# Row maxima of two attention layers moved from one step ahead to two, with selects and preparation moved up and the low halves on GpSimd

## The edit

In layers 2 and 3 step p now issues scores(p), maxima(p+2), average(p-1) on TensorE, and VectorE works on maxima(p+2). The low half of layers 2 and 3 goes from VectorE to GpSimd, which also waits for the spread of step p+2 before it begins; the scatters of rows, until now sent one behind the other at the start of the layer, are sent in the steps of chunk 0 behind the low halves, two to a step in layer 2 and four in layer 3. The preparation of the next chunk and the selects move one step or more up, and select 2 uses the PSUM tile acc in place of misc, for which the turning of the outputs waits.

```diff
-        SELECT_AT = {0: 2, 1: 3, 3: 4, 5: 5, 8: 6, 9: 7}
-        SHARED_AT = {2: 0, 4: 1, 6: 2, 7: 3}
+        SELECT_AT = {0: (2, 3), 2: (4,), 4: (5,), 6: (6,), 8: (7,)}
+        SHARED_AT = {1: 0, 3: 1, 5: 2, 7: 3}
-        PREPARE = range(10, 15)
+        PREPARE = range(9, 14)
...
# GpSimd
+                def pair_low(i, p):
+                    p_high.wait(pool, stage, i, 2 * p + 1)
+                    pool.tensor_tensor(p16_2[:, p % 2, 1, :], p32_2[:, p % 2, :], p16_2[:, p % 2, 0, :], ALU.subtract)\
+                        .then_inc(p_low.sem, 1)
...
-                        if p + 1 < STEPS or more:
-                            at_step(diag_made, pool, stage, i, p + 1)
-                        prob_low(i, p, 0)
-                        prob_low(i, p, 1)
+                        ahead = 1 if layer == 1 else 2
+                        if p + ahead < STEPS or more:
+                            at_step(diag_made, pool, stage, i, p + ahead)
+                        if layer == 1:
+                            prob_low(i, p, 0)
+                            prob_low(i, p, 1)
+                        else:
+                            pair_low(i, p)
                         if isinstance(i, int) and i == 0:
                             for n in range(per_step * p, per_step * p + per_step):
                                 send_row_tile(layer, n // ALL, n % ALL)
-                if layer == 1:
-                    chunks1(pool, chunk)
-                else:
-                    for n in range(per_step * STEPS):
-                        send_row_tile(layer, n // ALL, n % ALL)
+                chunks1(pool, chunk)
...
# TensorE
                 def turn_o(i):
                     o_made.wait(pe, stage, i, 3)
+                    if i < NCH - 1:
+                        stacked.wait(pe, stage, i + 1, 2)
...
                         scores(i, parity, p)
-                        if p + 1 < STEPS:
-                            maxima(i, parity, p + 1)
+                        if p + 2 < STEPS:
+                            maxima(i, parity, p + 2)
                         elif more:
-                            maxima(i + 1, 1 - parity, 0)
+                            maxima(i + 1, 1 - parity, p + 2 - STEPS)
...
                 maxima(0, 0, 0)
+                maxima(0, 0, 1)
...
# VectorE
-                def pair_low(i, p):
-                    p_high.wait(dve, stage, i, 2 * p + 1)
-                    dve.tensor_tensor(p16_2[:, p % 2, 1, :], p32_2[:, p % 2, :], p16_2[:, p % 2, 0, :], ALU.subtract)\
-                        .then_inc(p_low.sem, 1)
...
-                        if p + 1 < STEPS:
-                            maxima(i, p + 1)
+                        if p + 2 < STEPS:
+                            maxima(i, p + 2)
                         elif more:
-                            maxima(i + 1, 0)
-                        pair_low(i, p)
+                            maxima(i + 1, p + 2 - STEPS)
```

More of the change, by code:

```diff
@@ L861, in stack @@
                     sel_full.wait(act, stage, i, n)
-                    copy((k_stack if kind else q_stack)[:, g, :], (acc if n == 0 else misc)[:, :]).then_inc(stacked.sem, 1)
+                    copy((k_stack if kind else q_stack)[:, g, :], (acc if n in (0, 2) else misc)[:, :]).then_inc(stacked.sem, 1)
                 def high(i, n, at, src, scale):
@@ L875, in prepare @@
                     if layer == 2:
-                        if p == 12:
+                        if p == 11:
                             high(i, 0, 0, acc, SCALE2)
                             high(i, 2, 1, misc, 1.0)
-                        if p == 13:
+                        if p == 12:
                             stack(i, 0)
                             keep_values(i, parity, 2)
-                        if p == 14:
+                        if p == 13:
                             stack(i, 1)
                     else:
-                        if p == 10:
+                        if p == 9:
                             proj_full.wait(act, stage, i, 0)
@@ L888, in prepare @@
                             high(i, 0, 1, misc, SCALE3)
+                        if p == 11:
+                            high(i, 2, 4, acc, 1.0)
                         if p == 12:
-                            high(i, 2, 4, acc, 1.0)
+                            keep_values(i, parity, 7)
                         if p == 13:
-                            keep_values(i, parity, 7)
-                        if p == 14:
                             stack(i, 0)
@@ L919, in chunk @@
                         exps(i, p)
-                        if p in SELECT_AT:
-                            stack(i, SELECT_AT[p])
+                        for n in SELECT_AT.get(p, ()):
+                            stack(i, n)
                         if layer == 3 and p in SHARED_AT:
@@ L1202, in select @@
                     g, kind = n // 2, n % 2
-                    dst = acc if n == 0 else misc
+                    dst = acc if n in (0, 2) else misc
                     mm(dst[:, :], pick_rows[:, 2 * kind, g, :, :, :].rearrange("p j r c -> p (j r c)"),
@@ L1234, in prepare @@
                             project(misc, w3q, xT)
-                        if p == 11:
+                        if p == 10:
                             proj_read_a.wait(pe, stage, i, 0)
@@ L1348, in shared_up @@
                 def shared_up(i, n):
[L1349 to L1352, removed]
+                    stacked.wait(pe, stage, i, n + 3)
                     mm(misc[:, :], ws1[:, n * P:(n + 1) * P], turned_rows_of(layer, i), True, True).then_inc(sh_up.sem, 1)
@@ L1381, in chunk @@
                             out_proj(i - 1)
[L1382 to L1387, removed]
+                        for n in SELECT_AT.get(p, ()):
+                            if n >= 4:
+                                if layer == 3:
+                                    sh_act.wait(pe, stage, i, n - 4)
+                                else:
+                                    stacked.wait(pe, stage, i, n - 1)
                             select(i, n)
@@ L1933, in prepare @@
                     if layer == 2:
-                        if p == 12:
+                        if p == 11:
                             low(i, 0, acc, scale)
                             low(i, 2, misc, 1.0)
-                        if p == 13:
+                        if p == 12:
                             keep_values(i, parity)
                     else:
+                        if p == 9:
+                            low(i, 0, misc, scale)
                         if p == 10:
-                            low(i, 0, misc, scale)
-                        if p == 11:
                             times(i, 0, acc, 2, scale)
@@ L2020, in attention @@
                 maxima(0, 0)
+                maxima(0, 1)
                 chunks1(dve, chunk)
```

## The program it belongs to

```python
# third layer
logits = jnp.einsum('bhsd,bhtd->bhst', q, k) * scale          # causal mask, then softmax
out = jnp.einsum('bhst,bhtd->bhsd', jax.nn.softmax(logits), v)
x = x + out @ w_out.T
# fourth layer: a rotary part, common to all heads, is added to each head's scores
scores = jnp.einsum('bqhd,bkhd->bhqk', q, k) + jnp.einsum('bqr,bkr->bqk', q_rope, k_rope)[:, None]
attn = jnp.einsum('bhqk,bkhd->bqhd', jax.nn.softmax(scores / scale), v)
shared = gelu(xf @ ws1 + bs1) @ ws2 + bs2                     # a feed-forward part done beside it
```

## The kernel as it stood

| what | value |
|---|---|
| median of 3 runs | 2781.5 us (2777.66 to 2785.63) |
| the profiled execution, and its span | 2777.83 us, 2775.9 us |
| busy over the span: PE, VectorE, ScalarE, GpSimd | 2092.6, 1914.6, 1378.4, 728.0 us |
| first and last spread of maxima (L1961) in layers 2 and 3 | 1226.5 and 2553.5 us |
| low halves (L1969) counted in 1390 to 1600 us (layer 2), one to a step | 55 |
| low halves counted in 2140 to 2420 us (layer 3) | 57 |
| the low half of a step on VectorE (L1969), one reduction pair and spread (L1957, L1958, L1961) | 951 ns; 424 + 680 + 692 ns |

### Profiler output for the unedited kernel

How to read it: one execution, slowest core, us unless ns; L and a number is a source line. 1 busy time by engine, 2 the same in 40 slices (tenths; PEclk the granted TensorE clock), 3 DMA queues, 4 the chain that set the end, 5 groups by cost and what they waited for, 6 DMA issues and landing times.

```text
span 2775.9 us, 65853 instructions
## 1 busy us (share of the span) xinstructions
PE 2092.6 (75%) x23246; PEld 1407.5 (51%) x23247; DVE 1914.6 (69%) x4031; ACT 1378.4 (50%) x2794; POOL 728.0 (26%) x674
## 2 busy tenths in 40 slices
PE   1545679999997888067777785845898888887894
PEld 0213456666665667044444443633555555555663
DVE  2245768787887888567777776766666666665675
ACT  0231457676776555025555554521666655555552
POOL 0020875454554333331000000433700000000453
PEclk9775989999999999556667666975989998888997
DMA  8800120000000112202000000220100000000124
GB/s 222 146 0 0 36 89 2 3 2 3 2 2 8 47 47 58 66 27 67 1 1 1 1 1 7 55 58 16 47 2 2 2 1 2 1 1 5 54 63 120
DMA packets 109664, 88.07 MB, mean 32 GB/s; under 512 B 11240, under 2 KB 95816, under 8 KB 109424
## 3 DMA queue, kind: packets, MB, share of 16 engines
q1 hardware_dynamic: 97840, 60.82, 9.1%
q0 software_dynamic: 11584, 23.91, 2.6%
HBM read 45.26 MB, written 39.43 MB: 31 GB/s over the span
## 4 chain that ended last, share of the span: by engine, by line
PE 48%; DVE 30%; issue 11%; POOL 5%; ACT 3%; DMA 1%; DVEq 1%; SPq 1%; ACTq 0%; POOLq 0%
PE duo L1020 12%; PE mo L1020 12%; PE misc L1020 7%; PE pt L1020 5%; DVE nmax L1958 5%; DVE qT L1961 5%; PE acc L1020 4%; PE ob L1020 4%; POOL slot_rows L623 2%; DVE nmax L2076 2%; DVE v L1802 2%; DVE nmax L1957 1%; DVE v L1969 1%; DVE v L1794 1%; DVE region L2079 1%
## 5 line engine op out<-in xcount | busy, mean ns | idle before, releaser
L662 POOL DMA_INDIRECT results<-probT,dest_no x202 | 214.5, 1062 | 1334.3 <-ACT probT L701 1298.1
L637 POOL TENSOR_TENSOR v<-v 128x512 f16<-128x512 f32 x256 | 290.7, 1158 | 298.7 <-DVE region L2079 298.1
L1957 DVE TENSOR_REDUCE nmax<-duo 128x2 f32<-128x256 f32 x256 | 108.5, 424 | 306.3 <-PE duo L1020 306.0
L903 ACT ACTIVATE v<-mo 128x384 f32<-128x384 f32 x352 | 174.0, 494 | 262.7 <-PE mo L1020 192.2
L1020 PE MATMUL ob<-wm,v 128*128 128x9 f16 (+1 forms) x5856 | 259.4, 180 | 18.9 <-DVE v L1794 10.7
L1020 PEld LDWEIGHTS ob<-wm,v 128*128 128x128 f16 x5856 | 240.3, 100 | 59.0 <-issue 26.8
L961 ACT ACTIVATE v<-mo 128x512 f32<-128x512 f32 x256 | 153.3, 599 | 203.7 <-PE mo L1020 137.5
L1969 DVE TENSOR_TENSOR v<-v 128x768 f16<-128x768 f32 x256 | 243.5, 951 | 9.5 <-ACT v L904 8.7
L2076 DVE TENSOR_REDUCE nmax<-duo 128x2 f32<-128x512 f32 x256 | 164.8, 685 | 87.2 <-PE duo L1020 87.1
L1020 PE MATMUL mo<-qT,sixteen 128*128 128x256 f16 x704 | 139.8, 290 | 108.1 <-DVE qT L1961 106.5
L1020 PE MATMUL duo<-kT,wm 128*128 128x256 f16 x1212 | 173.1, 280 | 54.1 <-DVE kT L1790 28.2
(11 more groups left out here) (277 smaller groups left out, 4782.6 us busy)
## 6 DMA issues: line engine op xcount, KB each, us to landing
prob<-slot_rows SPq DMA_DIRECT2D x101, 130.0 KB
qT<-results SPq DMA_DIRECT2D x40, 256.0 KB, 3.0
slot_rows<-prob SPq DMA_DIRECT2D x4, 1300.0 KB, 18.8
slot_rows<-prob SPq DMA_DIRECT2D x4, 1235.0 KB, 19.0
xd<-in_L_ffn_w_dram SPq DMA_DIRECT2D x2, 2048.0 KB, 12.5
results<-probT,dest_no POOLq DMA_INDIRECT x202
slot_rows<-xd,slot_no POOLq DMA_INDIRECT x160, 2.3
x<-in_L_attn_x_dram SPq DMA_DIRECT2D x8, 256.0 KB, 4.3
```

Of the source, the lines that this page charges most:

```text
L637: pool.tensor_tensor(p16[:, p % 2, h, 1, :], p32[:, h, :], p16[:, p % 2, h, 0, :], ALU.subtract)\
L662: pool.indirect_dma_start(out=results[layer], out_offset=bass.IndirectOffsetOnAxis(ap=dest_no[:, 2 * b + t:2 * b + t + 1], axis=0), in_=y_ ...
L903: act.activation(p32_2[:, p % 2, own], src, ACT.Exp)
```

## Measured

The kernel now needs 1.7% less time.

The kernel went from 2783.3 us to 2735.9 us (medians of four runs each), a ratio of 0.983 with a 95% interval of 0.981 to 0.985: about 47 us less, where 64 us less were forecast. The range of 2660 to 2770 us holds the time.

What follows compares the result with a forecast made beforehand. The prediction took a loop over two steps through GpSimd to bound layer 2, and TensorE layer 3. Chunks 1 to 7 give -62 and -39 us, chunk 0 +7 and +30: -64 us, so 2718 us, between 2660 and 2770.

Steps and rivals of the forecast that it cites:

- Two steps ahead, the spread is ready when the scores want it.: Layer 2: scores no longer wait for the spread, for which TensorE idled 1.38 us of a 4.07 us step.
- The step of 3.25 us in layer 2: Chunks 1 to 7 of layer 2: 3.25 us a step with side work, from 3.8, saving 62 us over 112 steps.
- The loop named: Layer 2, over two steps: scores, maxima, reductions, spread, low half on GpSimd, average, scores again; 5.8 to 6.7 us.
- The prices it prints: Layer 2 loop: reductions 1.1 us, spread 0.7, low half 1.7, average 0.65, scores 1.0 to 1.6 by the clock.
- In layer 3 TensorE stays the bound, and I give back 0.35 of the 0.54 us.: Layer 3, chunks 1 to 7: of TensorE's 0.54 us idle a step, 0.35 us is saved, 39 us in all.
- Chunk 0, 7 us and 30 us more: Chunk 0, scatters alternating with low halves on GpSimd: 4.2 us a step in layer 2, 6.8 us in layer 3.
- The strongest way to a slower end: GpSimd detour sets steps of 3.9 us in layer 2, 5.1 us in layer 3: about 2850 us; slower had chance 0.08.

## Review

### Why the prediction was right in direction and wrong in two of its terms

**The main cause.** The maxima two steps ahead save 184 us, and the low halves on GpSimd, with their wait and with the scatters sent between them, give 128 us back. With selects and preparation moved up and nothing else, the kernel took 2792.2 us (2783 before); with the maxima two steps ahead added, 2607.7 us; with the low halves on GpSimd and the scatters between them as well, which is the whole change, 2735.9 us. The measured gain of 47 us is what is left. Of the 128 us, 65 lie in chunks 1 to 7 of layer 2 (337.3 us with the low halves on VectorE, 402.1 with them on GpSimd), 56 in the two chunks 0 (53.2 and 68.1 us against 68.3 and 108.9), and 1 in chunks 1 to 7 of layer 3. The prediction had no term for the selects and the preparation, which cost 9 us by themselves. That its total came within 17 us is partly luck: its gain was 44 us too large in chunks 1 to 7 of layer 2 and 28 us too small in those of layer 3.

**"Two steps ahead, the spread is ready when the scores want it."** This held. In 200 us of layer 2 TensorE had waited 41.4 us for the spread; after the change that wait is gone from the list, and it comes back (42.1 us) when, with the low halves on VectorE, the maxima alone are put one step back.

**The step of 3.25 us in layer 2.** This part of the prediction failed: chunks 1 to 7 took 402.1 us over 112 steps, 3.59 us each, and saved 18 us, where 62 us was forecast. The loop named was the right one. After the change the chain of waits goes from low half to low half in 7.51 us for two steps, at the low clock: low half 1.64, average 0.64, a select 0.87, scores 1.50, maxima 0.88, reductions 1.04, spread 0.70, and 0.24 for the hand-overs between engines. The forecast had 6.7 us at most. The prices it prints come to 5.75 us; the 0.95 us that are left can only be the maxima, for which it prints none. The select and the hand-overs, 1.11 us together, had no term: the side work was named only in the choice of 3.25 us within 2.9 to 3.35.

Nor was the loop compared with TensorE's own work at the low clock. In these 7.51 us TensorE was busy 6.71 us, so at that clock shorter waits could have given back about the idle 0.80 us. Over chunks 1 to 7 TensorE's idle time fell by 33 us (93.9 to 60.7), but its busy time rose by 15 us (326.4 to 341.4); why it rose is open. When GpSimd did not wait for the spread two steps ahead, the chunks fell from 402.1 to 376.5 us; with the low half on VectorE, 0.95 us long, to 337.3 us.

**The clock probably made this larger.** TensorE's granted clock in 1400 to 1600 us, in layer 2, was 0.70 before, 0.73 after, and 0.87 with the low halves on VectorE. In that stretch the windows and the counts of low halves give, for a step, 3.06 us busy and 0.51 us idle after (171.36 us busy, 56 steps), and 2.65 and 0.38 us with the low halves on VectorE (175.14 us busy, 66 steps). Of the 0.54 us between the two, 0.41 us is less busy time for the same work, and 0.13 us is less waiting. How the clock falls shows in four windows of the kernel after (PE busy is the second number, the granted clock the third from the end):

```profile
1551.00:1553.00 2.00, 0.81 (x11) 0.36 (x10) 1.73 (x4) 1.64 (x5) 1.23 (x1) 1.00 0.00 0
1553.00:1555.00 2.00, 1.54 (x22) 0.93 (x23) 0.95 (x1) 0.00 (x0) 1.29 (x2) 0.56 0.00 0
1555.00:1557.00 2.00, 2.00 (x16) 1.15 (x15) 0.00 (x0) 1.09 (x3) 0.75 (x1) 0.50 0.00 0
1557.00:1559.00 2.00, 2.00 (x28) 1.39 (x28) 1.59 (x3) 1.15 (x4) 0.00 (x0) 0.50 0.00 0
```

In the first window, at full clock (1.00, 2.4 GHz), the loop leaves TensorE idle 1.2 of 2 us; then the clock drops to 0.50 (1.2 GHz), and in the last two windows the same engine has no idle time. The same shows around them: TensorE idled 3.1 of 9 us in 1544 to 1553 us at full clock, and 1.6 of 23 us in 1554 to 1577 us at the low one. At the faster clock it is the loop that holds the step, at the low clock for the most part TensorE's own work, and idle time on TensorE comes ahead of the fall of the clock; that the one brings the other is read from these rows, not tried alone. The Trainium skill, in "TensorE: Matmul & The Clock Gate", section "HAM oscillation — how this bites in real kernels", describes a kernel in which waiting for data sends the clock down again and again; the trace here agrees in kind (1.00 to 0.50 in the rows above), with a wait on another engine, 1.9 us at the longest, in place of a DMA.

**"In layer 3 TensorE stays the bound, and I give back 0.35 of the 0.54 us."** The bound was right, and one term was missing. 534.3 to 467.5 us over 112 steps is 0.60 us a step, more than the idle time itself. The windows of chunks 1 to 7, before and after (PE busy is the second number):

```profile
2025.00:2559.26 534.26, 473.04 (x5310) 305.07 (x5310) 360.78 (x625) 321.03 (x613) 0.00 (x0) 0.91 0.01 2
```

```profile
2046.77:2514.23 467.46, 437.81 (x5274) 292.83 (x5274) 267.09 (x506) 317.47 (x609) 183.97 (x112) 0.98 0.01 2
```

TensorE's idle time fell from 61.2 to 29.7 us, 0.28 us a step, which is less than the 0.35 forecast. The other 0.31 us a step is its busy time, which fell from 473.0 to 437.8 us and which the sum took as fixed. The granted clock rose from 0.91 to 0.98 in the same windows; that the clock shortened the busy time is argued from these rows, not tried alone.

**Chunk 0, 7 us and 30 us more.** Measured 5.2 and 32.1 us, for the reason given: GpSimd does two or four scatters and a low half in every step, 6.6 us in layer 3. With the low halves of chunk 0 alone given back to VectorE, and the scatters sent in one go, the kernel took 2668.5 us. Chunk 0 then fell below its time before as well, to 50.7 and 64.4 us, since two steps ahead pays there too: with all low halves on VectorE it took 64.9 and 76.9 us with the maxima one step ahead, and 53.2 and 68.1 us with them two ahead.

**The strongest way to a slower end, in which the detour over GpSimd sets a step of 3.9 us in layer 2.** It did not come to that: 3.59 us. But its mechanism, the detour over GpSimd, is the loss: 3.01 us a step with the low halves on VectorE. In the kernel before, the low halves on GpSimd with the scatters between them, and nothing else changed, gave 2816.2 us, 32 us slower than the 2784.3 us beside it, all of it in chunk 0. The prediction looked for what GpSimd would bound, and did not ask whether VectorE needed the relief. Before the change VectorE was busy 52.42 of 70 us in layer 2, the low half of 0.95 us a step among it; with the maxima two steps ahead and the low half kept there it was busy 65.26 of 70 us, and the steps were shorter for it, not longer.

The Trainium skill, in "GPSIMD Engine Reference", section 3.1, calls VectorE the rule for elementwise work and gives GpSimd 1.96 times its time for an f32 add with N = 2048. The rows here give 1.73 times (1642 against 951 ns, 768 columns, a subtraction), and the kernel with the low halves kept on VectorE was 128 us faster.

### What to carry to other kernels

When a change removes one wait, draw the next loop with all that the engine does in program order between its links, side work and hand-overs among them, and compare it at both clocks. Work moved to a slower engine to relieve one that is idle a quarter of the time should be tried apart from the rest: here the change without that move took 2607.7 us. Give an engine that has a burst of other work to send, as GpSimd has the scatters, no link of the critical loop while that burst lasts: chunk 0 of layer 3 took 108.9 us with the low halves there and 64.4 us without.

### What the hardware showed unexpectedly

- VectorE's spread (512 columns from two f32 inputs in SBUF, the identity read four times and the four maxima) and GpSimd's subtraction from SBUF do not run side by side: the spread took 1.87 us instead of 0.69 when it began inside a low half, and ended 0.54 us behind it. The Trainium skill, in "SBUF — State Buffer", section "Who interferes with whom", says that a VectorE instruction with two SBUF inputs contends with a GpSimd instruction that reads SBUF; this run agrees.
- GpSimd's scatters do not lengthen the spread: it took 691 ns in the mean beside them.
- Shorter waits came with a higher granted clock, and the busy time then fell by more than the waits: between the low halves on GpSimd (0.73) and on VectorE (0.87), 0.41 of 0.54 us a step in layer 2. The clock was not varied alone.
